# One block for the blend and batch norm of the weighted attention layers, with node sums taken tile by tile

### Which function is being tuned?

```python
def _batchnorm(h, gamma, beta):
    mu = h.mean(axis=0)
    var = h.var(axis=0)
    return gamma * (h - mu) * jax.lax.rsqrt(var + EPS) + beta

# inside _transformer_conv, after alpha, the softmax weights a and the messages:
out = jax.ops.segment_sum(msg, tgt, num_segments=n).reshape(n, HID)
x_r = h @ Wskip + bskip
beta = jax.nn.sigmoid(jnp.concatenate([out, x_r, out - x_r], axis=-1) @ Wbeta)
return beta * x_r + (1.0 - beta) * out

for l in range(LAYERS):          # LAYERS = 2
    h_res = h
    h = _transformer_conv(h, src, tgt, edge_attr, Wq[l], bq[l], ...)
    h = jax.nn.relu(_batchnorm(h, bn_gamma[l], bn_beta[l]))
    h = h + h_res
```

### Which lines change?

`blend_and_norm` holds the layer's end in one block. VectorE subtracts `skip - ta` while ScalarE takes the exponential; the blend is one operation per tile (25 of 128x128) in place of two over all tiles; TensorE adds each tile as soon as it is blended. The difference to the mean is made per group of five tiles, ScalarE squares each group, and TensorE adds the squares behind it into a second PSUM bank. ScalarE takes one square root of a single column right after the exponential and the real one at the end. The matmuls are written out in place of a loop. The closing five VectorE operations are as before.

```diff
@@ -1903,19 +1903,72 @@
             pool_did.did(G.memset(run_max[:, :, :], UNSET))
             pool_did.need(pool, pool_did.n)
 
-        def node_sum(src):
-
+        def blend_and_norm(sums, We, skip, gate, gate2, gamma, beta):
+            exp_at, squared_at, rooted_at = scalar_did.n + 1, scalar_did.n + 2, scalar_did.n + 3 + GROUPS
+            summed_at, squares_at = tensor_did.n + 1, tensor_did.n + 2
+            group = lambda t3, g: t3[:, g * GROUP:(g + 1) * GROUP, :]
+            gate_known, blended, centred = [], [], []
+            mean, rstd = col[:, 2, :], col[:, 3, :]
             with nc.Block(no_gpsimd_drain=True) as block:
+                @block.vector
+                def _(dve):
+                    vec_op(V.tensor_scalar(qe[:, :, :], sums[:, :, :, C], 1e-30, None, ALU.max))
+                    vec_op(V.reciprocal(qe[:, :, :], qe[:, :, :]))
+                    vec_op(V.tensor_tensor(heads_of(tb[:, :, :]), spread(We.rearrange("p (h c) -> p h c", h=HEADS), 1, T),
+                                           spread(sums[:, :, :, C + 1], 3, C), ALU.mult))
+                    vec_op(V.tensor_tensor(heads_of(tb[:, :, :]), heads_of(tb[:, :, :]), sums[:, :, :, 0:C], ALU.add))
+                    vec_op(V.tensor_tensor(heads_of(ta[:, :, :]), heads_of(tb[:, :, :]), spread(qe[:, :, :], 3, C), ALU.mult))
+                    vec_op(V.tensor_tensor(tb[:, :, :], ta[:, :, :], spread(col[:, 0, :], 1, T), ALU.mult))
+                    vec_op(V.tensor_reduce(gate, tb[:, :, :], X, ALU.add))
+                    vec_op(V.tensor_tensor(gate, gate, gate2, ALU.add))
+                    gate_known.append(vector_did.n)
+                    vec_op(V.tensor_tensor(tb[:, :, :], skip, ta[:, :, :], ALU.subtract))
+                    scalar_did.need(dve, exp_at)
+                    vec_op(V.tensor_scalar(gate, gate, 1.0, None, ALU.add))
+                    vec_op(V.reciprocal(gate, gate))
+                    for t in range(T):
+                        blended.append(vector_did.did(V.scalar_tensor_tensor(
+                            out=tb[:, t, :], in0=tb[:, t, :], scalar=gate[:, t:t + 1], in1=ta[:, t, :],
+                            op0=ALU.mult, op1=ALU.add)))
+                    tensor_did.need(dve, summed_at)
+                    vec_op(V.tensor_scalar(mean, ps[:, 0, 0:D], 1.0 / N, None, ALU.mult))
+                    for g in range(GROUPS):
+                        centred.append(vector_did.did(V.tensor_tensor(group(ta, g), group(tb, g), spread(mean, 1, GROUP),
+                                                                      ALU.subtract)))
+                    scalar_did.need(dve, rooted_at)
+                    vec_op(V.reciprocal(rstd, rstd))
+                    vec_op(V.tensor_tensor(rstd, rstd, gamma, ALU.mult))
+                    vec_op(V.tensor_tensor(ta[:, :, :], ta[:, :, :], spread(rstd, 1, T), ALU.mult))
+                    vec_op(V.tensor_tensor(ta[:, :, :], ta[:, :, :], spread(beta, 1, T), ALU.add))
+                    vec_op(V.scalar_tensor_tensor(out=h_all[:, :, :], in0=ta[:, :, :], scalar=0.0, in1=h_all[:, :, :],
+                                                  op0=ALU.max, op1=ALU.add))
+
+                @block.scalar
+                def _(act):
+                    vector_did.need(act, gate_known[0])
+                    scalar_did.did(A.activation(gate, gate, ACT.Exp, scale=-1.0))
+                    scalar_did.did(A.activation(rstd[:, 0:1], eps_ln[:, 0:1], ACT.Sqrt))
+                    for g in range(GROUPS):
+                        vector_did.need(act, centred[g])
+                        scalar_did.did(A.activation(group(tb, g), group(ta, g), ACT.Square))
+                    tensor_did.need(act, squares_at)
+                    scalar_did.need(act, scalar_did.n)
+                    scalar_did.did(A.activation(rstd, ps[:, 1, 0:D], ACT.Sqrt, bias=eps_ln[:, 0:1], scale=1.0 / N))
+
                 @block.tensor
                 def _(pe):
-
-                    nc.tensor.matmul(ps[:, 0, 0:D], valid[:, :], src[:, T - 1, :], start=True, stop=False)
-                    with pe.Fori(0, GROUPS - 1) as q:
-                        for k in range(GROUP):
-                            nc.tensor.matmul(ps[:, 0, 0:D], onesf[:, :], flat(src)[:, bass.ds(q * (GROUP * D) + k * D, D)],
-                                             start=False, stop=False)
-                    for t in range(T - GROUP, T - 1):
-                        mm = nc.tensor.matmul(ps[:, 0, 0:D], onesf[:, :], src[:, t, :], start=False, stop=(t == T - 2))
+                    def add_tiles(bank, t):
+                        return nc.tensor.matmul(ps[:, bank, 0:D], (valid if t == T - 1 else onesf)[:, :], tb[:, t, :],
+                                                start=(t == 0), stop=(t == T - 1))
+
+                    for t in range(T):
+                        vector_did.need(pe, blended[t])
+                        mm = add_tiles(0, t)
+                    tensor_did.did(mm)
+                    for t in range(T):
+                        if t % GROUP == 0:
+                            scalar_did.need(pe, squared_at + t // GROUP + 1)
+                        mm = add_tiles(1, t)
                     tensor_did.did(mm)
 
 
@@ -1978,45 +2031,7 @@
                         lambda: V.tensor_tensor(col[:, 1, :], wb[:, D:2 * D], wb[:, 2 * D:3 * D], ALU.subtract),
                         lambda: V.tensor_tensor(tb[:, :, :], skip, spread(col[:, 1, :], 1, T), ALU.mult),
                         lambda: V.tensor_reduce(gate2, tb[:, :, :], X, ALU.add)))
-            vector_block(
-                lambda: V.tensor_scalar(qe[:, :, :], sums[:, :, :, C], 1e-30, None, ALU.max),
-                lambda: V.reciprocal(qe[:, :, :], qe[:, :, :]),
-
-                lambda: V.tensor_tensor(heads_of(tb[:, :, :]), spread(We.rearrange("p (h c) -> p h c", h=HEADS), 1, T),
-                                        spread(sums[:, :, :, C + 1], 3, C), ALU.mult),
-                lambda: V.tensor_tensor(heads_of(tb[:, :, :]), heads_of(tb[:, :, :]), sums[:, :, :, 0:C], ALU.add),
-                lambda: V.tensor_tensor(heads_of(ta[:, :, :]), heads_of(tb[:, :, :]), spread(qe[:, :, :], 3, C), ALU.mult),
-                lambda: V.tensor_tensor(tb[:, :, :], ta[:, :, :], spread(col[:, 0, :], 1, T), ALU.mult),
-                lambda: V.tensor_reduce(gate, tb[:, :, :], X, ALU.add),
-                lambda: V.tensor_tensor(gate, gate, gate2, ALU.add))
-            with nc.Block(no_gpsimd_drain=True) as block:
-                @block.scalar
-                def _(act):
-                    scalar_did.did(A.activation(gate, gate, ACT.Exp, scale=-1.0))
-            vector_block(
-                lambda: V.tensor_scalar(gate, gate, 1.0, None, ALU.add),
-                lambda: V.reciprocal(gate, gate),
-                lambda: V.tensor_tensor(tb[:, :, :], skip, ta[:, :, :], ALU.subtract),
-                lambda: V.tensor_tensor(tb[:, :, :], tb[:, :, :], spread(gate, 2, D), ALU.mult),
-                lambda: V.tensor_tensor(tb[:, :, :], tb[:, :, :], ta[:, :, :], ALU.add))
-
-            node_sum(tb[:, :, :])
-            vector_block(
-                lambda: V.tensor_scalar(col[:, 2, :], ps[:, 0, 0:D], 1.0 / N, None, ALU.mult),
-                lambda: V.tensor_tensor(ta[:, :, :], tb[:, :, :], spread(col[:, 2, :], 1, T), ALU.subtract),
-                lambda: V.tensor_tensor(tb[:, :, :], ta[:, :, :], ta[:, :, :], ALU.mult))
-            node_sum(tb[:, :, :])
-            with nc.Block(no_gpsimd_drain=True) as block:
-                @block.scalar
-                def _(act):
-                    scalar_did.did(A.activation(col[:, 3, :], ps[:, 0, 0:D], ACT.Sqrt, bias=eps_ln[:, 0:1], scale=1.0 / N))
-            vector_block(
-                lambda: V.reciprocal(col[:, 3, :], col[:, 3, :]),
-                lambda: V.tensor_tensor(col[:, 3, :], col[:, 3, :], v_gate[:, l, 3 * D:4 * D], ALU.mult),
-                lambda: V.tensor_tensor(ta[:, :, :], ta[:, :, :], spread(col[:, 3, :], 1, T), ALU.mult),
-                lambda: V.tensor_tensor(ta[:, :, :], ta[:, :, :], spread(v_gate[:, l, 4 * D:5 * D], 1, T), ALU.add),
-                lambda: V.scalar_tensor_tensor(out=h_all[:, :, :], in0=ta[:, :, :], scalar=0.0, in1=h_all[:, :, :],
-                                               op0=ALU.max, op1=ALU.add))
+            blend_and_norm(sums, We, skip, gate, gate2, v_gate[:, l, 3 * D:4 * D], v_gate[:, l, 4 * D:5 * D])
         add_to_x(h_all[:, :, :])
```

### What did one profiled run look like?

The page is one execution under the profiler, slowest core; times in us unless marked ns, Lnnn a source line. Parts: engine busy times, 40 slices in busy tenths (PEclk is TensorE's granted clock), DMA queues, the critical chain, the costliest instruction groups (busy, mean ns, idle before and its releaser), DMA issues. The chain is left out here.

```text
span 4766.1 us, 71661 instructions
## 1 busy us (share of the span) xinstructions
PE 1983.1 (42%) x10811; PEld 1628.5 (34%) x10811; DVE 3286.5 (69%) x11406; ACT 1509.1 (32%) x4563; POOL 2875.2 (60%) x2933
## 2 busy tenths in 40 slices
PE   1000000000025544244444344444278889788886
PEld 1000000000024434233333233333257667576675
DVE  6751788888868888766666666666656566565664
ACT  0210333333313333221111011111046556566564
POOL 1466666666237777337777257777147567476675
PEclk9999999999975555565555565555599999899997
DMA  1011334333124444223333133333146466465563
GB/s 40 15 15 28 50 46 46 46 47 46 21 48 95 92 93 94 58 75 105 105 105 105 38 98 105 104 104 105 30 146 187 114 179 180 115 186 143 154 185 83
DMA packets 459269, 432.58 MB, mean 91 GB/s; under 512 B 286355, under 2 KB 363948, under 8 KB 458579
## 3 DMA queue, kind: packets, MB, share of 16 engines
q0 software_dynamic: 117728, 289.15, 25.6%
q1 hardware_dynamic: 341366, 141.77, 12.2%
HBM read 377.67 MB, written 52.93 MB: 90 GB/s over the span
## 5 line engine op out<-in xcount | busy, mean ns | idle before, releaser
L1667 POOL DMA_INDIRECT rows<-table,sources x1344 | 1305.5, 971 | 623.4 <-issue 394.1
L1715 PE MATMUL ps<-pv,ident 128*128 128x136 f32 (+1 forms) x2688 | 717.5, 447 | 1010.2 <-DVE pv L1818 1009.6
L1715 PEld LDWEIGHTS ps<-pv,ident 128*128 128x128 f32 x2688 | 612.4, 326 | 1110.6 <-DVE pv L1818 1110.6
L2596 POOL DMA_INDIRECT rows<-table,sources x768 | 735.4, 958 | 270.0 <-issue 241.7
L1065 POOL DMA_INDIRECT stage<-table,slot x520 | 522.2, 1004 | 277.3 <-issue 152.0
L897 PE MATMUL ps<-ident,htile 128*128 128x128 f32 x125 | 25.2, 349 | 1280.1 <-ACT htile L872 1275.1
L1680 ACT ACTIVATE pv<-dif 128x16 f32<-128x16 f32 x336 | 77.9, 232 | 1399.6 <-DVE dif L1806 1399.3
L897 PEld LDWEIGHTS ps<-ident,htile 128*128 128x128 f32 x125 | 19.2, 181 | 1286.6 <-ACT htile L872 1276.3
L1784 DVE TENSOR_TENSOR prod<-rows,stage 128x512 f32<-128x512 f32 x224 | 155.1, 692 | 340.1 <-issue 250.8
L2614 PE MATMUL ps<-stage,query_now 128*128 128x400 f32 x768 | 303.6, 523 | 77.1 <-ACT query_now L2708 77.1
L2497 DVE TENSOR_TENSOR prod<-rows,stage 128x512 f32<-128x512 f32 x192 | 136.5, 711 | 175.0 <-issue 145.3
(11 more groups left out here) (506 smaller groups left out, 5944.2 us busy)
## 6 DMA issues: line engine op xcount, KB each, us to landing
x_all<-edge_bias SPq DMA_DIRECT2D x192, 400.0 KB
rows<-table,sources POOLq DMA_INDIRECT x2112, 2.8
edge_bias<-stage SPq DMA_DIRECT2D x28, 800.0 KB
table<-stage SPq DMA_DIRECT2D x150, 128.0 KB
sources<-source_ranks SPq DMA_DIRECT2D x528, 2.0 KB
stage<-table,slot POOLq DMA_INDIRECT x520, 2.9
slot<-slots SPq DMA_DIRECT2D x336, 4.0 KB, 1.7
slot<-slots SPq DMA_DIRECT2D x192, 2.0 KB
```

What stands on the lines that cost most here:

```text
L1667: G.indirect_dma_start(out=rows[:, j, r, 0:table.shape[1]], out_offset=None, in_=table, in_offset=bass.IndirectOffsetOnAxis(ap=sources[:, ...
L1715: mm = nc.tensor.matmul(ps[:, j % 2, 0:W], ident[:, :], pv[:, j, r, 0:W], start=(r == 0), stop=(r == RANKS - 1))
L2596: G.indirect_dma_start(out=rows[:, j, r, 0:table.shape[1]], out_offset=None, in_=table, in_offset=bass.IndirectOffsetOnAxis(ap=sources[:, ...
```

### What were the times without the change?

| | before |
|---|---|
| time, median of 3 runs | 4764.74 us (4756.6 to 4770.27) |
| the profiled execution, its own time | 4767.92 us |
| its span in the profile | 4766.1 us |
| busy PE, DVE, ACT, POOL | 42%, 69%, 32%, 60% of the span |

### Did it help?

Faster: a run takes 0.73% less time than it did.

The changed kernel takes 4728.6 us (median of 4 runs, 4726.2 to 4733.1) where the kernel before takes 4767.1 (median of 4, 4756.6 to 4770.3): a ratio of 0.9927, 95% interval 0.9915 to 0.9939, so 0.7% or about 35 us faster by the ratio (the two medians lie 38.5 us apart). The prediction was 4731 us.

The account below looks back on a forecast made before the run. The layer's end, where nothing else runs, was taken to set the end twice: its terms sum to 21.8 to 23.3 us for 39.9, saving 17 us a layer, 34 in both, giving 4731 us, range 4717 to 4744.

Parts of the forecast that it names:

- the stretch from the gate to the reciprocal: Layer's end, 2693.53 to 2733.45 us before: only these 39.9 us change, to 21.8 to 23.3 us.
- The blend per tile: VectorE's blend of 25 tiles: some 0.2 us a tile, 5 to 6 us in all, TensorE behind it slower.
- a sum at the high level: TensorE's sum of 25 tiles at the high clock level: 6.6 us, from the last eight records' 1.06 us.
- The first sum with its start: TensorE's first sum behind the blend, its start included: 8.3 us.
- the second sum: TensorE's sum of the squares, with ScalarE staying ahead of it: 6.6 to 8.1 us.
- the mean and the first centred group: Step between the first sum and the first group's squares: 1.4 us.
- the root: Square root at the end of the stretch, after the second sum: 0.6 us.
- TensorE as the slower behind the blend: First sum: TensorE slower than VectorE's blend, which takes 5 to 6 us; sum 6.6 us at the high level.
- The strongest way to a slower kernel: Both sums: tile-wise waits cost about a microsecond each, sums some 30 us and more, kernel about 4785 us; no separate chance.
- The milder way: Both sums: TensorE stays at 1.2 GHz, some 13 us each, kernel still 4750 us; no separate chance.

### Why was the prediction right?

**The main cause.** In each of the two layers TensorE's two sums over nodes, about 8 us each, stood behind VectorE's work and now run beside it, and ScalarE takes over the squares. That is 26 of the 35 us: in a kernel with all of it in one block but whole arrays handed over and the squares on VectorE, the stretch from the gate to the reciprocal took 34.9 and 35.0 us in the two layers, with all tiles streamed 22.3 and 21.8. How the second half's share, 13 us in both layers, divides between the streaming and the move of the squares to ScalarE was not measured. The other 9.6 us (79.5 before to 69.9, both layers together) come from joining the blocks. Each stretch forecasts the whole kernel's time: nothing else runs beside a layer's end, and what was saved there came out as 0.9927 of the time before.

**The way of the forecast.** The forecast was 21.8 to 23.3 us for the stretch that was 39.9 us, 34 us saved in both layers, and 4731 us for the kernel. Measured were 22.3 and 21.8 us, 35.4 us saved, and in a second profile of the same kernel 21.6 and 22.5. That the first measurement's median, 4728.6 us, came within 3 us of 4731 is partly luck: the runs of the kernel before lie up to 13.7 us apart, and timed again the changed kernel took 4749.0 us beside 4785.4 for the kernel before. The saving is what held: 0.9927 and 0.9932 of the time before.

**The blend's terms.** The blend per tile was taken as some 0.2 us a tile, 5 to 6 us for 25 tiles, from the 1.09 ns a column of a full operation. It measured 6.65 us, 0.266 us a tile. One pass over 25 tiles is so hardly shorter than the two full passes before (7.0 us); what it gives is the early start of TensorE, not time of VectorE. The miss cost nothing in the changed kernel, since TensorE ended later anyway. By the Trainium skill, "VectorE: DVE Perf Modes", section "The TRN2 errata — SBUF-src ops pay a fixed extra latency per instruction", many small tiles pay per tile what a large one pays once; the trace agrees: an operation of 128x3200 takes 3492 ns, and one of these of 128x128 takes 347 ns, much more than a twenty-fifth (140 ns).

**TensorE's speed.** The prediction took 6.6 us for a sum at the high level, from the last eight records of a sum (1.06 us). That was too long: a sum wholly at 2.4 GHz takes 5.9 us. A record lasts some 275 ns while the next starts 0.12 us after it (50 records in 5.9 us), so the eight records' time holds a tail of 0.16 us that comes once in a sum, and it was multiplied along. The first sum with its start, from the first blend on, was taken as 8.3 us and measured 8.3 and 7.8 us, in the second profile 9.2 and 8.4 (from its first matmul on 7.8, 7.4, 8.8 and 8.0); the second sum, 6.6 to 8.1 by the prediction, measured 7.5, 7.5, 5.9 and 7.5. The three of 7.5 us ran partly at 1.2 GHz, as all four first sums did; the one of 5.9 ran wholly at 2.4 GHz and lies below the forecast. The small terms were each taken 0.2 us too long: the mean and the first centred group 1.4 us (1.2 measured), the root 0.6 (0.4). So the first profile's 22.3 us came out of terms that nearly all held, and in the second profile a longer first sum and a shorter second one cancelled, which is luck.

The granted clock of the changed kernel through the first layer's two sums and the idle time between them:

```profile
2697.40:2701.40 4.00, 3.95 (x18) 3.95 (x19) 4.00 (x16) 0.00 (x0) 0.00 (x0) 0.50 0.00 0
2701.40:2705.30 3.90, 3.88 (x34) 3.69 (x32) 2.29 (x9) 0.00 (x0) 0.00 (x0) 0.97 0.00 0
2705.30:2707.30 2.00, 0.01 (x1) 0.01 (x1) 1.94 (x4) 0.79 (x2) 0.00 (x0) 1.00 0.00 0
2707.30:2709.30 2.00, 2.00 (x14) 2.00 (x15) 2.00 (x3) 2.00 (x3) 0.00 (x0) 0.79 0.03 8
2709.30:2711.30 2.00, 2.00 (x11) 2.00 (x11) 0.11 (x1) 0.88 (x2) 0.00 (x0) 0.50 0.00 0
2711.30:2714.80 3.50, 3.47 (x29) 3.28 (x27) 0.00 (x0) 0.00 (x0) 0.00 (x0) 0.92 0.00 0
```

After 25 us without a matmul, TensorE began at 0.50, which is 1.2 GHz: 18 records in the first 4.0 us against 34 in the next 3.9, near 2.4 GHz. By the Trainium skill, "TensorE: Matmul & The Clock Gate", section "What's actually happening", the default state is the throttled one and activity lifts it; the trace agrees with the rise.

**Which engine sets the first sum.** The prediction had TensorE as the slower behind the blend. It was: it ended 1.6 us behind the last tile. But by the prediction's sizes it would have been the slower even at full clock (6.6 us against 5 to 6 for the blend), and there the order is the other way round (5.9 against 6.65): the two sizes were wrong together, and the order came out as said only by the low clock at the sum's start, which the prediction had counted in. With extra matmuls in TensorE's idle time up to 0.7 us before the first tile, the clock was 1.00 all through, the sum took 6.8 us instead of 7.8, and ended 0.6 us behind the blend.

**The feared hand-overs.** The strongest way to a slower kernel was that each of the 25 tile-wise waits costs TensorE about a microsecond. They cost next to nothing: at a granted clock of 1.00 the first sum with its 25 waits took 6.8 us behind a blend of 6.65, and the second, with a wait for each group, 5.9. At a microsecond each, the 25 waits of the first sum and the five of the second would have added some 60 us in both layers, so about 4791 us, where the prediction gave 4785. The milder way, a TensorE at 1.2 GHz all through both sums, didn't come either; its 13 us a sum were twice the 6.6 that was too long, and 28 records in 6.0 us at 0.50 make some 11 us for the 50 of a sum (an estimate).

**What joining the blocks gave.** The 39.9 us before and the 34.9 us of one block without streaming differ by 5.0 us. Four lines of the kernel before, first layer (the small gate step behind the exponential, VectorE's squares, the start of the second sum, the table load for the root):

```profile
2694.70 0.18 DVE L1997 TENSOR_SCALAR sm<-sm 128x25 f32<-128x25 f32 x1 [1.16 <-PEq L1992]
...
2718.62 3.49 DVE L2007 TENSOR_TENSOR tb<-ta 128x3200 f32<-128x3200 f32 x1
2722.68 0.77 PE L1912 MATMUL ps<-tb,valid 128*128 128x128 f32 x2 [8.34 <-PEq L508]
...
2731.43 1.28 ACT L2012 ACT_TABLE_LOAD   x1 [37.10 <-PEq L1908]
```

By the timelines 1.2 us are the exponential, now beside VectorE's difference; 1.3 us the table load for the root, now right behind the exponential (beside VectorE's difference, where the prediction had it beside the blend); 2.0 us the hand-overs at the five other meetings of all engines (VectorE's squares end at 2722.11 and TensorE starts at 2722.68, 0.57 us later, where one block leaves 0.06); the rest shorter sums (15.7 us in place of 16.3), at a higher granted clock. By the Trainium skill, "ScalarE: Activation LUTs", section "What ACT_TABLE_LOAD costs", a load takes about 1283 ns; the trace has 1.28 us for it, both on the path before and beside it after. The squares needed no load of their own: ScalarE's five group squares run without one between the root of one column and the real root.

### What carries over to other kernels?

Where engines take turns on whole arrays and nothing else runs, cut the array into tiles and let a consumer follow its producer: what is gained is the shorter of two times that stood one behind the other, less a first and a last tile, and it can be read from the trace before as a sum of rows. A consumer that just came out of idleness may be on a low clock, so take its time from a stretch that began in the same way, and read its full speed from a long run of records, not from a short tail. Joining blocks alone gave 5 us a layer here against 13 for the streaming together with the squares' move to ScalarE; measure the two apart before crediting either.

### What did the runs show of the hardware?

The clock's fall could come late, and it didn't always come. In the changed kernel TensorE was idle for 2.0 us between the sums at a granted clock of 1.00, began the second sum, and fell to 0.50 about 1.2 us into it, while it was busy (an estimate from a mean of 0.79 over the sum's first 2.0 us and 0.50 over the next 2.0). The same kernel profiled again kept 1.00 through that sum in its first layer (5.9 us) and took 7.5 us in its second, after the same 2.0 us of idleness; the kernel with extra matmuls up to the first tile did the same. In the five profiles with ScalarE's squares ahead of the second sum there are ten such sums, each after 2.0 to 2.1 us of idleness: in six the clock fell to 0.50 (in one of them right at the start, a mean of 0.51 over the first 2.0 us) and the sum took 7.5 us, in four it stayed at 1.00 and the sum took 5.9. And 76 extra matmuls that ended 3.5 us before the first tile made the first sum longer (8.8 us) than none in the first profile (7.8), within what the changed kernel shows by itself (7.4 to 8.8). What decides whether it falls wasn't settled; it moves a stretch by up to 1.6 us and so the kernel by no more than its runs differ.
